# Longer rows in the loads of a graph convolution's adjacency, with x and u in four parts, on eight cores

## The chip, the cores and the metric

The kernel runs on all 8 cores of one Trainium2 chip. Each core has its own TensorE (PE), VectorE (DVE), ScalarE (ACT), GpSimd (POOL), SyncE (SP), its on-chip memory and 16 DMA engines. The cores exchange nothing. The metric is the device time of the slowest core, in microseconds (us).

## The reference, cut to what matters

```python
# x: 8192 x 64, adj: 8192 x 8192, u: 8192 x 64, all float32
keep = (u >= 0.1)
x_drop = x * keep / 0.9
h = x + adj @ x_drop
out = (h - mean(h, axis=-1)) / sqrt(var(h, axis=-1) + 1e-5)
```

The matrix adj is 256 MiB, and every element of it is used once. Each core computes 1024 of the 8192 rows of the result, so it reads 32 MiB of adj and all of x and u (4 MiB together).

## The kernel before, in words

The 8192 columns of adj are taken as 64 tiles of 128 (`TILES`), the core's 1024 rows as 8 blocks of 128 (`BLOCKS`). The host packs adj transposed, so that a load brings, for each of the 128 partitions, one contiguous row of numbers, and one load is one contiguous piece of HBM. A tile of one block is 512 bytes of such a row.

`GROUPS` (L34) is the whole plan of the work. The blocks are taken in three groups of 4, 3 and 1. Each group goes over all 64 tiles, cut into chunks, and a chunk is one DMA, with one semaphore of its own:

- Group 0, 4 blocks: 16 chunks of 4 tiles. A row is 4 x 4 x 512 B = 8 KB, a load 1 MiB.
- Group 1, 3 blocks: 10 chunks of 6 tiles and one of 4. A row is 9 KB (the last 6 KB), a load 1152 KB.
- Group 2, 1 block: 9 chunks of 12, 12, 11, 9, 7, 5, 4, 3 and 1 tiles. Rows go from 6 KB down to 0.5 KB.

x and u come in 8 parts of 8 tiles (`PARTS`, `PART_TILES`, L30 and L31). A part holds x of its tiles and then u of its tiles, so that a row is 8 x 64 x 4 B x 2 = 4 KB and a load 512 KB.

`sync_program` (L128) issues all loads from one queue, SP's, in the order of use. In group 0 a part of x and u is issued ahead of the chunk that begins with its first tile (L131 to L134), then the chunk (L140). The on-chip buffer `adj_ring` has 40960 columns a partition: group 0 fills the first 32768, group 2 the last 8192, and group 1 goes over group 0's place again. So ahead of each of its chunks SP waits on `adj_used` (L138) until PE is through with every chunk of group 0 that begins below the new one's last column. Groups 0 and 2 wait for nothing, but all of it is one queue, in order.

`vector_program` (L219) makes x_drop in place of u, part by part: a compare and multiply (L224), then a multiply by 1/0.9 (L229), after which it raises `drop_ready`. Later it copies the sums of a group out of PSUM (L235), adds x (L240) and does the normalization (L247 to L261), with ACT's square root between (L168).

`tensor_program` (L171) waits for a chunk (L198) and, in group 0, for the part's x_drop (L202), and does one product for each tile (L175): the tile of x_drop is the stationary operand, the chunk's columns of adj move, so that 4 blocks are 512 columns, 3 are 384 and one is 128. Each product is two records of MATMUL and two of LDWEIGHTS. The sum comes out transposed, and `turn_back` (L178) turns it with products of 128 x 64 (L182), after the first chunk of the next group. In group 2 the last two chunks (`DIRECT_CHUNKS`, 4 tiles) are multiplied the other way round (L207), straight into the place of the turned sum. The last output is stored by SP (L143), the earlier 7 blocks' by ACT (L165).

Of the kernel before, what the change touches and what calls it, by code (L numbers as in the profile page):

```python
# [21 lines left out]
D = 64  # L22
P = 128
TILES = N // P
# [2 lines left out]
EPS = 1e-5  # L27


PARTS = 8  # L30
PART_TILES = TILES // PARTS  # L31


GROUPS = [(4, [4] * 16), (3, [6] * 10 + [4]), (1, [12, 12, 11, 9, 7, 5, 4, 3, 1])]  # L34
LAST = len(GROUPS) - 1

DIRECT_CHUNKS = 2
FIRST_BLOCK = [sum(blocks for blocks, _ in GROUPS[:g]) for g in range(len(GROUPS))]
CHUNKS_BEFORE = [sum(len(chunks) for _, chunks in GROUPS[:g]) for g in range(len(GROUPS))]

assert sum(blocks for blocks, _ in GROUPS) == BLOCKS and GROUPS[LAST][0] == 1
assert all(sum(chunks) == TILES for _, chunks in GROUPS)


RING_FIRST = [0, 0, GROUPS[0][0] * P * TILES]
RING = RING_FIRST[LAST] + GROUPS[LAST][0] * P * TILES


def chunks_of(group):

    blocks, counts = GROUPS[group]
    start = FIRST_BLOCK[group] * P * N
    return [(sum(counts[:i]), count, RING_FIRST[group] + sum(counts[:i]) * blocks * P,
             start + sum(counts[:i]) * blocks * P * P) for i, count in enumerate(counts)]


def first_group_chunks_under(columns):

    return sum(at < columns for _, _, at, _ in chunks_of(0))


def build(nc, xu, adj, out):
# [4 lines left out]
    with ExitStack() as ctx:  # L67
        def sb(name, shape):
            return ctx.enter_context(nc.sbuf_tensor(name, shape, fp32))
# [4 lines left out]
        def sem(name):  # L74
            return ctx.enter_context(nc.semaphore(name))
# [3 lines left out]
        x_and_u = sb("x_and_u", [P, 2 * TILES * D])  # L79
# [13 lines left out]

        xu_loaded = [sem(f"xu_loaded{i}") for i in range(PARTS)]
        adj_loaded = [[sem(f"adj_loaded{g}_{i}") for i in range(len(counts))] for g, (_, counts) in enumerate(GROUPS)]
# [6 lines left out]
        drop_ready = sem("drop_ready")  # L102
# [8 lines left out]
        out_stored = sem("out_stored")  # L111

        def part_cols(part):
            first = part * 2 * PART_TILES * D
            return slice(first, first + PART_TILES * D), slice(first + PART_TILES * D, first + 2 * PART_TILES * D)

        def x_tile(t, tiles=1):
            first = part_cols(t // PART_TILES)[0].start + t % PART_TILES * D
            return x_and_u[:, first:first + tiles * D]

        def drop_tile(t):
            first = part_cols(t // PART_TILES)[1].start + t % PART_TILES * D
            return x_and_u[:, first:first + D]

        def group_cols(g):
            return slice(FIRST_BLOCK[g] * D, (FIRST_BLOCK[g] + GROUPS[g][0]) * D)

        def sync_program(sp):  # L128
            for g, (blocks, _) in enumerate(GROUPS):
                for i, (before, count, at, first) in enumerate(chunks_of(g)):  # L130
                    if g == 0 and before % PART_TILES == 0:  # L131
                        part = before // PART_TILES
                        cols = slice(part * 2 * PART_TILES * D, (part + 1) * 2 * PART_TILES * D)
                        sp.dma_start(x_and_u[:, cols], xu[part]).then_inc(xu_loaded[part], 16)  # L134
                    width = count * blocks * P
                    if g == 1:

                        sp.wait_ge(adj_used, first_group_chunks_under(at + width))  # L138
                    block = adj[first:first + width * P].rearrange("(p c) -> p c", p=P)
                    sp.dma_start(adj_ring[:, at:at + width], block).then_inc(adj_loaded[g][i], 16)  # L140

            sp.wait_ge(normed_ready, LAST + 1)
            sp.dma_start(out[:, group_cols(LAST)], normed[:, group_cols(LAST)]).then_inc(out_stored, 16)  # L143

            sp.wait_ge(out_stored, 16 * 2)
# [25 lines left out]
        def tensor_program(pe):  # L171
            def transposed_product(g, t, at, first, last):
                half = t % 2
                cols = GROUPS[g][0] * P
                return nc.tensor.matmul(acc[g][half * D:(half + 1) * D, 0:cols], drop_tile(t),  # L175
                                        adj_ring[:, at:at + cols], start=first, stop=last)

            def turn_back(g):  # L178

                pe.wait_ge(acc_copied, g + 1)  # L180
                for b in range(GROUPS[g][0]):
                    last = nc.tensor.matmul(back[g][:, b * D:(b + 1) * D], acc_sb[:, b * P:(b + 1) * P], twofold[:],  # L182
                                            start=(g < LAST), stop=(g < LAST))
                if g < LAST:
                    last.then_inc(back_ready, 1)


            pe.wait_ge(twofold_ready, 1)
            for g, (blocks, counts) in enumerate(GROUPS):
                direct = len(counts) - (DIRECT_CHUNKS if g == LAST else 0)  # L190
                turned = sum(counts[:direct])
                if g == LAST:

                    turn_back(g - 1)
                    nc.tensor.matmul(back[g][:, 0:D], identity[:], x_tile(FIRST_BLOCK[g]), start=True, stop=False)  # L195
                for i, (before, count, at, _) in enumerate(chunks_of(g)):

                    pe.wait_ge(adj_loaded[g][i], 16)  # L198
                    for t in range(before, before + count):
                        if g == 0 and t % PART_TILES == 0:  # L200

                            pe.wait_ge(drop_ready, t // PART_TILES + 1)  # L202
                        column = at + (t - before) * blocks * P
                        if i < direct:
                            last = transposed_product(g, t, column, t < 2, t >= turned - 2)
                        else:
                            last = nc.tensor.matmul(back[g][:, 0:D], adj_ring[:, column:column + P], drop_tile(t),  # L207
                                                    start=False, stop=(t == TILES - 1))
                    if i < direct:
                        last.then_inc(adj_used, 1)  # L210
                    elif i == len(counts) - 1:
                        last.then_inc(back_ready, 1)
                    if 0 < g < LAST and i == 0:
                        turn_back(g - 1)
                    if g == LAST and i == direct:

                        turn_back(g)

        def vector_program(dve):  # L219
            for i in range(PARTS):  # L220
                x_cols, u_cols = part_cols(i)

                dve.wait_ge(xu_loaded[i], 16)
                nc.vector.scalar_tensor_tensor(out=x_and_u[:, u_cols], in0=x_and_u[:, u_cols], scalar=P_DROP,  # L224
                                               in1=x_and_u[:, x_cols], op0=ALU.is_ge, op1=ALU.mult
                                               ).then_inc(kept_ready, 1)

                dve.wait_ge(kept_ready, i + 1)
                nc.vector.tensor_scalar(x_and_u[:, u_cols], x_and_u[:, u_cols], 1.0 / (1.0 - P_DROP), None,  # L229
                                        ALU.mult).then_inc(drop_ready, 1)  # L230
            for g, (blocks, counts) in enumerate(GROUPS):
# [6 lines left out]
                if g < LAST:  # L238
                    rows = summed[:, 0:blocks * D]
                    nc.vector.tensor_tensor(rows, back[g][:, 0:blocks * D], x_tile(FIRST_BLOCK[g], blocks),  # L240
                                            ALU.add).then_inc(sum_ready, 1)

                    dve.wait_ge(sum_ready, g + 1)
                else:
                    rows = back[g][:, 0:D]
# [19 lines left out]
                dve.wait_ge(normed_ready, g + 1)  # L265

        sync_program(nc.sync)
        gpsimd_program(nc.gpsimd)
        scalar_program(nc.scalar)
        tensor_program(nc.tensor)  # L270
        vector_program(nc.vector)

# [34 lines left out]
```

## Time and profile before

| what | us |
|---|---|
| time, median of 3 runs (all: 124.02, 125.18, 125.25) | 125.18 |
| the profiled execution's own time | 124.35 |
| span of its slowest core, core 6, first to last instruction | 123.0 |
| spans of all cores | 121.7 to 123.0 |
| PE busy on core 6 | 70.4 |
| DVE busy on core 6 | 16.1 |

The profiled execution took 1.35 us more than the span of its slowest core: what lies before the first and after the last instruction. All rows shown are of core 6 where no other is named. Bandwidths count 1 GB/s as 10^9 bytes a second, so that 1 MiB is 1.049 MB.

### The profile page before, as it was taken

What the parts mean: (1) busy time and instruction counts of PE and PEld (TensorE: products, weight loads), DVE (VectorE), ACT (ScalarE), POOL (GpSimd) and SP (SyncE); (2) the same over time, 40 slices, a digit from 0 to 9 for tenths busy, and PEclk for the clock granted to TensorE, in tenths of its full rate; (3) what the DMA queues carried; (4) which work ended last, traced back from release to release, by engine and by line L of the source; (5) the groups of instructions that cost most, each with busy time, mean ns of one, the idle gap of its engine ahead of it and who ended that gap; (6) DMA issues with size and microseconds to landing.
All of it is one profiled execution on the core that took longest, in us unless ns stands there. A gap on an engine that the chain in (4) does not pass through costs nothing.

```text
span 123.0 us, 939 instructions; the slowest of 8 cores (121.7 to 123.0 us)
## 1 busy us (share of the span) xinstructions
PE 70.4 (57%) x402; PEld 27.1 (22%) x402; DVE 16.1 (13%) x48; ACT 2.2 (2%) x4; POOL 1.1 (1%) x8
## 2 busy tenths in 40 slices
PE   0008924565369852466428869555676544978790
PEld 0002110111102110011102125211122211457690
DVE  0300200301203002030030104300000000044002
ACT  0000000000000000000000001400000000000000
POOL 3000000000000000000000000000000000000000
PEclk9999999999955899999995999999999999999999
DMA  2989999999999999999999999999999999999911
GB/s 75 264 266 280 354 312 298 354 340 356 352 266 378 333 354 344 297 385 328 332 356 340 312 342 357 336 336 324 342 354 324 311 315 328 342 363 316 299 54 61
DMA packets 6627, 38.06 MB, mean 309 GB/s; under 512 B 864, under 2 KB 1248, under 8 KB 3296
## 3 DMA queue, kind: packets, MB, share of 16 engines
q1 hardware_dynamic: 6480, 37.78, 92.8%
q10 hardware_dynamic: 144, 0.23, 0.5%
q8 instruction: 3, 0.05, 0.1%
HBM read 37.75 MB, written 0.26 MB: 309 GB/s over the span
## 4 chain that ended last, share of the span: by engine, by line
DMA 51%; SPq 37%; PE 8%; issue 1%; DVE 1%; ACT 0%
DMA adj_ring<-adj_chunks 51%; SPq L140 28%; SPq L134 9%; PE acc L175 7%; PE back L207 1%; DVE normed L261 0%; ACT std L168 0%; DVE stats L247 0%; PE back L182 0%; DVE mean_var L252 0%; DVE rstd L256 0%
## 5 line engine op out<-in xcount | busy, mean ns | idle before, releaser
L175 PE MATMUL acc<-adj_ring,x_and_u 128*64 128x512 f32 (+2 forms) x376 | 67.1, 496 | 49.0 <-DMA adj_ring<-adj_chunks 49.0
L175 PEld LDWEIGHTS acc<-adj_ring,x_and_u 128*64 128x64 f32 x376 | 24.0, 142 | 90.7 <-DMA adj_ring<-adj_chunks 62.0
L224 DVE SCALAR_TENSOR_TENSOR x_and_u<-x_and_u 128x512 f32<-128x512 f32 x8 | 5.5, 692 | 54.2 <-DMA x_and_u<-xu 54.2
L235 DVE COPY acc_sb<-acc 128x512 f32<-128x512 f32 (+2 forms) x3 | 1.5, 514 | 42.4 <-PE acc L175 42.4
L229 DVE TENSOR_SCALAR x_and_u<-x_and_u 128x512 f32<-128x512 f32 x8 | 3.4, 426 | 0.3
L182 PE MATMUL back<-twofold,acc_sb 128*128 128x64 f32 x16 | 2.4, 281 | 0.7 <-DVE acc_sb L235 0.7
L168 ACT ACT_TABLE_LOAD x1 | 1.3, 1283 | 76.6 <-DVE mean_var L252 76.6
L182 PEld LDWEIGHTS back<-twofold,acc_sb 128*128 128x128 f32 x16 | 2.0, 191 | 2.0 <-DVE acc_sb L235 1.4
L261 DVE TENSOR_SCALAR normed<-summed,mean_var,rstd 128x64 f32<-128x64 f32 x7 | 1.7, 309 | 0.1
L168 ACT ACTIVATE std<-mean_var,eps 128x4 f32<-128x4 f32 (+2 forms) x3 | 0.9, 296 | 42.2 <-DVE mean_var L252 42.2
L240 DVE TENSOR_TENSOR summed<-back,x_and_u 128x256 f32<-128x256 f32 (+1 forms) x2 | 0.8, 392 | 5.0 <-PE back L182 5.0
L207 PE MATMUL back<-x_and_u,adj_ring 128*128 128x64 f32 x8 | 1.3, 281 | 0.0
L247 DVE BATCH_NORM_STATS2 stats<-summed 128x6 f32<-128x64 f32 x7 | 1.1, 214 | 0.1
L207 PEld LDWEIGHTS back<-x_and_u,adj_ring 128*128 128x128 f32 x8 | 1.0, 191 | 0.2 <-DMA adj_ring<-adj_chunks 0.2
L252 DVE BATCH_NORM_AGGREGATE mean_var<-stats 128x2 f32<-128x6 f32 x8 | 0.9, 161 | 0.1
L256 DVE RECIPROCAL rstd<-std 128x4 f32<-128x4 f32 (+2 forms) x3 | 0.5, 172 | 2.4 <-ACT std L168 2.4
L195 PE MATMUL back<-x_and_u,identity 128*128 128x64 f32 x2 | 0.4, 275 | 0.0
L247 DVE BATCH_NORM_STATS2 stats<-back 128x6 f32<-128x64 f32 x1 | 0.2, 231 | 0.9 <-PE back L207 0.9
L261 DVE TENSOR_SCALAR normed<-back,mean_var,rstd 128x64 f32<-128x64 f32 x1 | 0.3, 343 | 0.0
L155 POOL TENSOR_TENSOR twofold<-identity 128x64 f32<-128x64 f32 x1 | 0.3, 319 | 0.1
L195 PEld LDWEIGHTS back<-x_and_u,identity 128*128 128x128 f32 x2 | 0.3, 192 | 0.0
L151 POOL TENSOR_SCALAR_AFFINE_SELECT identity<-identity 128x128 f32<-128x128 f32 x1 | 0.3, 293 | 0.2 <-POOL identity L149 0.2
(6 smaller groups left out, 0.7 us busy)
## 6 DMA issues: line engine op xcount, KB each, us to landing
adj_ring<-adj_chunks SPq DMA_DIRECT2D x16, 1024.0 KB, 28.3
adj_ring<-adj_chunks SPq DMA_DIRECT2D x10, 1152.0 KB, 34.9
x_and_u<-xu SPq DMA_DIRECT2D x8, 512.0 KB, 25.8
adj_ring<-adj_chunks SPq DMA_DIRECT2D x3, 768.0 KB, 35.0
adj_ring<-adj_chunks SPq DMA_DIRECT2D x1, 704.0 KB, 33.6
adj_ring<-adj_chunks SPq DMA_DIRECT2D x1, 576.0 KB, 32.8
adj_ring<-adj_chunks SPq DMA_DIRECT2D x1, 448.0 KB, 30.6
adj_ring<-adj_chunks SPq DMA_DIRECT2D x1, 320.0 KB, 27.6
```

What stands on the lines that cost most here:

```text
L134: sp.dma_start(x_and_u[:, cols], xu[part]).then_inc(xu_loaded[part], 16)
L140: sp.dma_start(adj_ring[:, at:at + width], block).then_inc(adj_loaded[g][i], 16)
L168: nc.scalar.activation(std[:, 0:blocks], mean_var[:, 0:blocks, 1], ACT.Sqrt, bias=eps[:]).then_inc(std_ready, 1)
L175: return nc.tensor.matmul(acc[g][half * D:(half + 1) * D, 0:cols], drop_tile(t), adj_ring[:, at:at + cols], start=first, stop=last)
L182: last = nc.tensor.matmul(back[g][:, b * D:(b + 1) * D], acc_sb[:, b * P:(b + 1) * P], twofold[:], start=(g < LAST), stop=(g < LAST))
L207: last = nc.tensor.matmul(back[g][:, 0:D], adj_ring[:, column:column + P], drop_tile(t), start=False, stop=(t == TILES - 1))
L224: nc.vector.scalar_tensor_tensor(out=x_and_u[:, u_cols], in0=x_and_u[:, u_cols], scalar=P_DROP, in1=x_and_u[:, x_cols], op0=ALU.is_ge, op1 ...
L229: nc.vector.tensor_scalar(x_and_u[:, u_cols], x_and_u[:, u_cols], 1.0 / (1.0 - P_DROP), None, ALU.mult).then_inc(drop_ready, 1)
L235: nc.vector.tensor_copy(acc_sb[:, 0:blocks * P], acc[g][:, 0:blocks * P]).then_inc(acc_copied, 1)
L247: last = nc.vector.bn_stats(stats[:, b, :], rows[:, b * D:(b + 1) * D])
L252: last = nc.vector.bn_aggr(mean_var[:, b, :], stats[:, b, :])
L261: last = nc.vector.tensor_scalar(normed[:, block * D:(block + 1) * D], rows[:, b * D:(b + 1) * D], mean_var[:, b, 0:1], rstd[:, b:b + 1], ...
```

## The change

Three things change, all in how the loads are cut. The arithmetic, the order of the tiles, the on-chip buffers and group 2 stay.

- Group 0 has 6 chunks of 4, 4, 8, 16, 16 and 16 tiles in place of 16 of 4: rows of 8, 8, 16, 32, 32 and 32 KB, loads of 1, 1, 2, 4, 4 and 4 MiB.
- Group 1 has 5 chunks of 20, 20, 12, 8 and 4 tiles in place of 11: rows of 30, 30, 18, 12 and 6 KB.
- x and u come in 4 parts of 8, 8, 16 and 32 tiles in place of 8 of 8: rows of 4, 4, 8 and 16 KB. So DVE's two operations run 4 times each, over 512, 512, 1024 and 2048 columns.

The host packs the same bytes to fit.

```diff
-PARTS = 8
-PART_TILES = TILES // PARTS
-GROUPS = [(4, [4] * 16), (3, [6] * 10 + [4]), (1, [12, 12, 11, 9, 7, 5, 4, 3, 1])]
+PART_TILES = [8, 8, 16, 32]
+PARTS = len(PART_TILES)
+PART_FIRST = [sum(PART_TILES[:i]) for i in range(PARTS)]
+PART_OF = [i for i, tiles in enumerate(PART_TILES) for _ in range(tiles)]
+GROUPS = [(4, [4, 4, 8, 16, 16, 16]), (3, [20, 20, 12, 8, 4]), (1, [12, 12, 11, 9, 7, 5, 4, 3, 1])]
...
         def part_cols(part):
-            first = part * 2 * PART_TILES * D
-            return slice(first, first + PART_TILES * D), slice(first + PART_TILES * D, first + 2 * PART_TILES * D)
+            first, middle = 2 * PART_FIRST[part] * D, (2 * PART_FIRST[part] + PART_TILES[part]) * D
+            return slice(first, middle), slice(middle, first + 2 * PART_TILES[part] * D)
...
                 for i, (before, count, at, first) in enumerate(chunks_of(g)):
-                    if g == 0 and before % PART_TILES == 0:
-                        part = before // PART_TILES
-                        cols = slice(part * 2 * PART_TILES * D, (part + 1) * 2 * PART_TILES * D)
-                        sp.dma_start(x_and_u[:, cols], xu[part]).then_inc(xu_loaded[part], 16)
+                    if g == 0 and before in PART_FIRST:
+                        part = PART_FIRST.index(before)
+                        cols = slice(2 * before * D, 2 * (before + PART_TILES[part]) * D)
+                        block = xu[cols.start * P:cols.stop * P].rearrange("(p c) -> p c", p=P)
+                        sp.dma_start(x_and_u[:, cols], block).then_inc(xu_loaded[part], 16)
...
-                        if g == 0 and t % PART_TILES == 0:
-                            pe.wait_ge(drop_ready, t // PART_TILES + 1)
+                        if g == 0 and t in PART_FIRST:
+                            pe.wait_ge(drop_ready, PART_OF[t] + 1)
```

SP's queue after the change, in order (xu: a part of x and u; a: a chunk of group 0, b of group 1, c of group 2): xu0, a0, a1, xu1, a2, xu2, a3, xu3, a4, a5, b0 to b4, c0 to c8. That is 24 loads in place of 44. The waits of L138 come out as: b0 for a0 to a2, b1 for a0 to a3, b2, b3 and b4 for a0 to a4.

## Rows read from the trace of the kernel before

**Rows 1.** The page: 40 slices of the span, then the DMA queues
```profile
PEclk9999999999955899999995999999999999999999
DMA  2989999999999999999999999999999999999911
GB/s 75 264 266 280 354 312 298 354 340 356 352 266 378 333 354 344 297 385 328 332 356 340 312 342 357 336 336 324 342 354 324 311 315 328 342 363 316 299 54 61
DMA packets 6627, 38.06 MB, mean 309 GB/s; under 512 B 864, under 2 KB 1248, under 8 KB 3296
q1 hardware_dynamic: 6480, 37.78, 92.8%
```

**Rows 2.** The chain that ended last, its end: start us, us, what
```profile
82.77 32.81 DMA adj_ring<-adj_chunks
...
115.62 3.25 PE acc L175 x50
```

**Rows 3.** Waits, SP's queue, and issues by size
```profile
SPq L140 <- PE acc L175: 16.7, 7, 8.0
...
adj_ring<-adj_chunks SPq DMA_DIRECT2D x16, 1024.0 KB, 28.3
adj_ring<-adj_chunks SPq DMA_DIRECT2D x10, 1152.0 KB, 34.9
```

**Rows 4.** Windows of two cores: PE, PEld, DVE, ACT, POOL, PEclk, DMA share, GB/s
```profile
core 4: us, PE busy (x) PEld busy (x) DVE busy (x) ACT busy (x) POOL busy (x), PEclk, DMA share, GB/s
20.00:60.00 40.00, 21.79 (x80) 5.24 (x80) 5.59 (x10) 0.00 (x0) 0.00 (x0) 0.93 1.00 338
66.00:100.00 34.00, 22.72 (x120) 8.24 (x116) 3.26 (x15) 1.58 (x2) 0.00 (x0) 0.96 1.00 329
...
core 6: us, PE busy (x) PEld busy (x) DVE busy (x) ACT busy (x) POOL busy (x), PEclk, DMA share, GB/s
20.00:60.00 40.00, 21.90 (x80) 5.12 (x80) 5.59 (x10) 0.00 (x0) 0.00 (x0) 0.91 1.00 338
66.00:100.00 34.00, 22.54 (x120) 8.19 (x116) 3.26 (x15) 1.58 (x2) 0.00 (x0) 0.97 1.00 334
104.00:110.00 6.00, 4.50 (x30) 2.34 (x30) 0.70 (x2) 0.00 (x0) 0.00 (x0) 1.00 0.98 342
```

**Rows 5.** DMA packets of windows 20:60, 66:100, 104:110 and 110:116
```profile
DMA packets 2259, 13.52 MB, mean 338 GB/s; under 512 B 249, under 2 KB 249, under 8 KB 971
...
DMA packets 1394, 11.37 MB, mean 334 GB/s; under 512 B 159, under 2 KB 159, under 8 KB 159
...
DMA packets 383, 2.05 MB, mean 342 GB/s; under 512 B 43, under 2 KB 43, under 8 KB 383
...
DMA packets 655, 1.92 MB, mean 319 GB/s; under 512 B 73, under 2 KB 145, under 8 KB 655
```

**Rows 6.** Timeline of PE: start us, us, line, xcount, idle before
```profile
37.11 3.68 PE L175 MATMUL acc<-adj_ring,x_and_u 128*64 128x512 f32 x8 [1.35 <-DMA adj_ring<-adj_chunks]
...
56.48 1.94 PE L175 MATMUL acc<-adj_ring,x_and_u 128*64 128x512 f32 x8 [1.94 <-DMA adj_ring<-adj_chunks]
...
65.07 5.18 PE L175 MATMUL acc<-adj_ring,x_and_u 128*64 128x512 f32 x16 [2.89 <-DMA adj_ring<-adj_chunks]
...
104.76 3.45 PE L175 MATMUL acc<-adj_ring,x_and_u 128*64 128x384 f32 x20 [1.88 <-DMA adj_ring<-adj_chunks]
...
109.98 2.84 PE L175 MATMUL acc<-adj_ring,x_and_u 128*64 128x128 f32 x48
...
113.20 1.52 PE L175 MATMUL acc<-adj_ring,x_and_u 128*64 128x128 f32 x22 [0.39 <-DMA adj_ring<-adj_chunks]
115.62 3.25 PE L175 MATMUL acc<-adj_ring,x_and_u 128*64 128x128 f32 x50 [0.89 <-DMA adj_ring<-adj_chunks]
```

**Rows 7.** Groups by line: DVE on x and u
```profile
L224 DVE SCALAR_TENSOR_TENSOR x_and_u<-x_and_u 128x512 f32<-128x512 f32 x8 | 5.5, 692 | 54.2 <-DMA x_and_u<-xu 54.2
L229 DVE TENSOR_SCALAR x_and_u<-x_and_u 128x512 f32<-128x512 f32 x8 | 3.4, 426 | 0.3
```

More of the change, by code:

```diff
@@ L113, in part_cols @@
         def part_cols(part):
-            first = part * 2 * PART_TILES * D
-            return slice(first, first + PART_TILES * D), slice(first + PART_TILES * D, first + 2 * PART_TILES * D)
+            first, middle = 2 * PART_FIRST[part] * D, (2 * PART_FIRST[part] + PART_TILES[part]) * D
+            return slice(first, middle), slice(middle, first + 2 * PART_TILES[part] * D)
         def x_tile(t, tiles=1):
-            first = part_cols(t // PART_TILES)[0].start + t % PART_TILES * D
+            first = part_cols(PART_OF[t])[0].start + (t - PART_FIRST[PART_OF[t]]) * D
             return x_and_u[:, first:first + tiles * D]
         def drop_tile(t):
-            first = part_cols(t // PART_TILES)[1].start + t % PART_TILES * D
+            first = part_cols(PART_OF[t])[1].start + (t - PART_FIRST[PART_OF[t]]) * D
             return x_and_u[:, first:first + D]
@@ L286 @@
         order = np.roll(np.arange(TILES), -core * BLOCKS)
-        both = np.stack([x_by_tile[order], u_by_tile[order]]).reshape(2, PARTS, PART_TILES, P, D)
-        xu = np.ascontiguousarray(both.transpose(1, 3, 0, 2, 4)).reshape(PARTS, P, 2 * PART_TILES * D)
+        both = np.stack([x_by_tile[order], u_by_tile[order]])
+        xu = np.empty(2 * TILES * P * D, x.dtype)
+        for first, tiles in zip(PART_FIRST, PART_TILES):
+            part = both[:, first:first + tiles].transpose(2, 0, 1, 3)
+            xu[2 * first * P * D:2 * (first + tiles) * P * D].reshape(part.shape)[...] = part
         mine = adj_by_tile[order[:BLOCKS]][:, order]
```

## The prediction

> **What bounds the kernel now.** I read the page's slices first, because they show whether one thing is busy throughout. The DMA digits are 9 from the third slice to the 38th, and the bandwidth there lies mostly between 300 and 360 GB/s [rows 1]. The chain that ended last says the same: its last long piece is a load of adj until 115.6 us, and behind it stand 3.25 us of PE's products [rows 2], then the turn, the normalization and the store, up to 123.0. So the time is a stream of 37.78 MB plus a tail of some 7 us. PE is not the bound: in group 0 a chunk of 4 tiles takes it 1.94 us, and it stood idle 1.94 us before that one, waiting for the load [rows 6]. To shorten the kernel, the stream must go faster, or the tail must get shorter. The tail's loads (group 2) are not touched.
>
> Next I asked whether the DMA engines ever run dry because SP issues too late. SP waited 16.7 us for PE in all [rows 3], but a load of 1 MiB landed 28.3 us after its issue, and one of 1152 KB 34.9 us after [rows 3]. At 338 GB/s that is 9.6 MB and 11.7 MB queued at the engines. No wait of SP (8.0 us at most) used that up, and the DMA share is 0.98 to 1.00 in each window [rows 4]. Issuing earlier can therefore gain nothing.
>
> What is left is the rate at which busy engines draw. Here the trace holds a natural experiment, since rows have different lengths in different stages. I leave out the packets under 512 B (they come at 16 per load and carry no data) and divide the others into the bytes [rows 5]:
> - 20 to 60 us, rows of 8 and 4 KB: 2259 - 249 = 2010 rows for 13.52 MB, 149 per MB, 40 / 13.52 = 2.96 us per MB.
> - 66 to 100 us, rows of 9 KB: 1235 rows for 11.37 MB, 109 per MB, 2.99 us per MB.
> - 104 to 110 us, rows of about 6 KB: 340 rows for 2.05 MB, 166 per MB, 2.93 us per MB.
> - 110 to 116 us, rows of about 3 KB: 582 rows for 1.92 MB, 303 per MB, 3.13 us per MB.
>
> The first three differ by 2%, and in the wrong order for the change: the longest rows have the lowest rate. It is so on the other cores too: core 4 goes from 338 to 329 GB/s between the first two windows, core 6 from 338 to 334 [rows 4]. I read this as a limit on bytes that lies beyond the DMA engines, which are merely kept busy by waiting for it.
>
> **A limit beside the Trainium skill.** All windows above lie at 329 to 343 GB/s [rows 4]. The HBM Reference of the Trainium skill, section Access, says that the two cores of a pair share their memory and that with both streaming each gets about 358 GB/s. By that figure (the page's, and an estimate) 37.78 MB would need no less than 105.5 us; the trace's stream lies below it, as it should, and whatever the rows, no more than a few per cent could be had.
>
> **The change part by part.**
>
> *Fewer, longer rows.* Rows removed: in x and u 8 x 128 become 4 x 128 (512 fewer), in group 0 16 x 128 become 6 x 128 (1280 fewer), in group 1 11 x 128 become 5 x 128 (768 fewer); 2560 in all, of 5632. Rows of 12 to 32 KB occur nowhere in the trace, so I bound their price from both sides. For a gain: from 104:110 to 110:116 the price rises by 0.198 us per MB for 137 rows more per MB, 0.00145 us a row, and 2560 rows fewer would save 3.7 us. For a loss: from 20:60 to 66:100 it rises by 0.031 us per MB for 40 rows less, 0.0008 us a row, and the change would cost 2.0 us; with core 4's 338 and 329 (2.96 and 3.04 us per MB) 5.1 us. I take 0. The two windows nearest to the new loads are the ones with long rows, and they show no gain from length; but 1% between two stages is too little to build a loss on.
>
> *Fewer loads.* 20 instructions of SP go (44 loads become 24), with 320 completion packets. SP's queue is far ahead, so this is worth 0.
>
> *The waits of b0 to b4 on `adj_used`.* A larger chunk is freed later, so I check each against the queue. a2 ends the first 5 MiB of the stream, so b0's wait is over in the first 25 us or so. a3 ends the first 10 MiB; before, these had landed at 37.1 us [rows 6] (the eighth chunk, behind 2 MiB of x and u). With 16 tiles at 1.94 us for 4 PE is through at 44.9, and b1 goes out. a4 ends 16 MiB; before, 16.5 MiB had landed at 56.5 us [rows 6], so it lands at about 55 and is used up at 62.8, when b2, b3, b4 and then group 2 can go. At that time the engines still hold the end of a5 and 7.9 MB of b0 and b1, which at 338 GB/s last until about 91 us. The latest wait has 28 us of cover; it costs 0. Were the cover gone, each microsecond late would be one of the total.
>
> *PE waits longer for bigger chunks.* Inside the stream this is hidden, since PE needs half of the time of the loads. It matters where group 1 ends. Its last bytes landed before at about 106.6 (20 matmuls from 104.76, the last 8 of them of the last chunk), and PE ended at 108.21 [rows 6]. The end of the new b4 lands at the same time. At 334 GB/s b4 (0.79 MB) takes 2.4 us, b3 4.7 us, b2 7.1 us, so b3 lands at 104.2, b2 at 99.5, b1 at 92.4. A tile of 3 blocks costs 3.45 / 10 = 0.345 us and b1, b2, b3, b4 cost 6.9, 4.1, 2.8 and 1.4 us: PE ends b1 at 99.3, b2 at 103.6, b3 at 107.0, b4 at 108.4, 0.2 us later than before. Behind it the 48 matmuls of group 2 end 0.2 us later, and the next two waits for loads have 0.39 and 0.89 us of idle before them [rows 6], which take it up: 0.
>
> *DVE.* 8 pairs of 692 and 426 ns become 4 of more columns [rows 7]. Even in proportion to the columns the last pair (2048, four times 512) takes 4.5 us, and its part lands some 12 us ahead of the chunk a4 that needs it: 0.
>
> The sum is 0 on the profiled execution's 124.35 us. The runs have a median of 125.18; I put the forecast midway, at 124.8.
>
> **Rivals.**
>
> *Longer rows draw faster.* For it speaks 110:116, where short rows cost 0.2 us a MB more, and that single slices reach 378 and 385 GB/s [rows 1]. Against it: the three windows with rows of 6 to 9 KB, and that 110:116 is also the end of the stream. It gives -3.7 us at the full price, 121.1, and -1.8 at half of it, 123.0, which I take. The page DMA: Bandwidth & Descriptors of the Trainium skill backs this rival: its section Bandwidth asks for loads of 1 MiB or more and lists 341 GB/s for 1 MB against 425 for 16 MB, with one core of the pair streaming. By those figures (an estimate from that page alone) loads of 4 MiB would draw well above the 338 seen here; the trace has 1152 KB loads no faster than the mixture of 1 MiB and 512 KB.
>
> *Longer rows draw slower.* This ends on the other side. Mechanism: the 16 engines read side by side, and with rows of 32 KB their places lie four times as far apart as with 8 KB, all at powers of two; the 9 KB window's lower rate on both cores [rows 4] would be its first sign. Place: group 0 and group 1, 20 to 105 us. Price: 2.0 us by core 6 and 5.1 by core 4; I take 2.5, since core 6 is the slowest, which gives 127.3. It decides from a mean rate 4 GB/s below before. The same page, section Latency and other measured facts, reports that copies lose rate where the rows of a tile lie a large power of two apart, from 207 GB/s at 512 KiB to 103 at 4 MiB. By that rule rows 32 KB apart are far from the harmful spacing, and the engines' places somewhat nearer; no run here shows it.
>
> *PE at the lower clock late in group 1.* Eight matmuls took 3.68 us at 37.1 where the granted clock was 5 tenths, and 1.94 elsewhere [rows 1, 6]. Long bursts could meet such a stretch at the end. If b3 and b4 (4.1 us) take 3.9 us more, PE ends group 1 at 112.3, the 48 matmuls of 2.84 us and those of 1.52 and 3.25 us behind them at about 120.4 in place of 118.9: +1.5, 126.3.
>
> *SP starves the engines*, if the queue takes fewer of the large loads than I think: some 2 to 3 us, 127.
>
> *The rows are split again on their way to the engines*, so that the change doesn't do what it says: no change, 124.8.
>
> **How the numbers follow.** Forecast, the stream's rate unchanged: 0.42. Faster rows 0.28, slower rows 0.18, PE's clock 0.05, starving 0.03, split rows 0.04. A measurement of this kernel tells about 1% from no change. Faster by over 1% is most of the second (0.25) and a spread of the forecast's own (0.04): 0.29. Slower: 0.15 of the third, 0.05 and 0.02 of the next, 0.04 of the forecast's spread: 0.26. Within 1%: 0.45. The range takes in 4/5 of the gain's full price and most of the loss: 121.8 to 127.8; the forecast's own range is 123.6 to 126.0.
>
> **What would show it.** Right: packets of the SP queue near 3600 (6480 less 2560 rows and 320 completions), a rate of 333 to 343 GB/s from 20 to 100 us, DMA digits of 9 throughout, the last product of group 1 ending within 1 us of 108.2, no SP wait after 65 us but the last. Wrong: a rate above 345 or below 330 GB/s in that window, or a gap in the DMA digits.

## The result and the profile after

| | median us | lowest to highest | runs |
|---|---|---|---|
| before | 124.31 | 123.3 to 125.47 | 22 |
| changed | 125.09 | 124.02 to 127.91 | 22 |

The ratio of changed to before is 1.0045 (95% interval 1.0023 to 1.0067): slower by some 0.56 us, which is less than I said one could tell from no change, and yet clear of zero with so many runs. The ratio leaves out executions in a slower state that every kernel here sometimes falls into (4 of the 22 of the changed kernel), and the medians do not, so these lie further apart (0.78 us). The forecast was 124.8 and no change: the time lies inside the range, and the change is small but real, where I had none. The profiled execution took 124.27 us, with a span of 123.0 us on its slowest core, now core 1; the rows below are of that core.

The page's slices and its DMA queues, to be set beside [rows 1]:

```profile
PE   0009802930009990004995498069938999989990
PEclk9999997699555899755599999976995599999999
DMA  4999999999979999999989998999999999999620
GB/s 129 225 338 272 394 325 320 373 341 341 341 261 362 362 325 352 330 352 341 368 309 324 320 350 310 360 340 340 336 304 334 328 345 310 332 346 337 209 84 11
DMA packets 3747, 38.06 MB, mean 310 GB/s; under 512 B 544, under 2 KB 928, under 8 KB 2208
q1 hardware_dynamic: 3600, 37.78, 92.5%
```

The rows were not split: 3600 packets, as counted. The DMA engines look as busy as before, and the bandwidth looks the same. The 7 in slice 12 is no gap: the views book a packet's time and bytes where it begins, and a packet of 32 KB took 1.5 us, so that on core 1 the stretch from 31 to 34 us reads a share of 1.16 and the one from 34 to 37 reads 0.81. What looks different is PE: its work comes in blocks with gaps of 0 between them, and the granted clock is at its lower level in more slices. Three views show what became of the waits. First who kept SP waiting [rows 3], then the timeline of PE [rows 6], then two windows [rows 4]:

```profile
SPq L145 <- PE acc L180: 58.6, 3, 19.9
```
```profile
36.98 8.89 PE L180 MATMUL acc<-adj_ring,x_and_u 128*64 128x512 f32 x32 [11.18 <-DMA adj_ring<-adj_chunks]
57.06 9.09 PE L180 MATMUL acc<-adj_ring,x_and_u 128*64 128x512 f32 x32 [11.18 <-DMA adj_ring<-adj_chunks]
...
92.83 17.29 PE L180 MATMUL acc<-adj_ring,x_and_u 128*64 128x384 f32 x88 [2.57 <-DMA adj_ring<-adj_chunks]
...
111.90 6.77 PE L180 MATMUL acc<-adj_ring,x_and_u 128*64 128x128 f32 x120
```
```profile
20.00:60.00 40.00, 16.86 (x56) 5.07 (x58) 5.44 (x4) 0.00 (x0) 0.00 (x0) 0.72 1.02 342
66.00:100.00 34.00, 23.81 (x110) 9.27 (x110) 3.26 (x15) 1.58 (x2) 0.00 (x0) 0.85 0.98 334
```

SP's waits grew from 16.7 to 58.6 us and cost nothing: the DMA share stays at 1.02 and 0.98. a3 and a4 arrived at 37.0 and 57.1. From b1's arrival at 92.83 PE ran 88 matmuls without a break until 110.12, where I had 108.4, and then the 120 of group 2, again without a wait for a load. On this core the end looks as if PE set it. That was my first theory.

A measure for this theory can be read from the records of single packets: the time from the landing of the last packet of adj to the end of PE's last product. In the kernel before it is 1.58 to 1.62 us on all eight cores. In the changed kernel it is 1.57 to 1.63 us on seven cores, and 2.10 on core 1. So PE was late by 0.5 us on core 1 alone, and on the other seven the stream of loads still set the end.

### The profile page after: what moved, and what is told of

Its sections match the earlier page's. It is cut to its first block, busy times and chain, and to the rows that moved or that the text cites. A ratio compares the mean times of both kernels' runs of the same rounds, so it can differ in the third digit from the quotient of the medians.

```text
span 123.0 us, 907 instructions; the slowest of 8 cores (120.1 to 123.0 us)
## 1 busy us (share of the span) xinstructions
PE 71.7 (58%) x402; PEld 30.2 (25%) x402; DVE 14.8 (12%) x40; ACT 2.2 (2%) x4; POOL 1.1 (1%) x8
## 4 chain that ended last, share of the span: by engine, by line
DMA 65%; PE 29%; SPq 2%; DVE 1%; issue 1%; ACT 0%; DVEq 0%
DMA adj_ring<-adj_chunks 65%; PE acc L180 27%; SPq L139 1%; SPq L145 1%; PE back L187 1%; PE back L212 1%; DVE acc_sb L240 0%; DVE normed L266 0%; ACT std L173 0%; DVE stats L252 0%; PE back L200 0%; DVE mean_var L257 0%; DVE rstd L261 0%; DVEq L239 0%
## 5 line engine op out<-in xcount | busy, mean ns | idle before, releaser
L180 PE MATMUL acc<-adj_ring,x_and_u 128*64 128x512 f32 (+2 forms) x376 | 68.4, 526 | 47.5 <-DMA adj_ring<-adj_chunks 47.5
L180 PEld LDWEIGHTS acc<-adj_ring,x_and_u 128*64 128x64 f32 x376 | 27.1, 154 | 87.4 <-DMA adj_ring<-adj_chunks 44.5
L229 DVE SCALAR_TENSOR_TENSOR x_and_u<-x_and_u 128x512 f32<-128x512 f32 (+2 forms) x4 | 4.9, 1226 | 40.1 <-DMA x_and_u<-xu 40.1
L234 DVE TENSOR_SCALAR x_and_u<-x_and_u 128x512 f32<-128x512 f32 (+2 forms) x4 | 2.8, 693 | 0.1
```

## The experiments

Every kernel was timed against the kernel before, on the same chip and in the same session, with 9 to 12 runs each in the comparison (6 for short_rows). The chips differ by 2%, so only ratios are compared. A second number helps where the ratio's interval is wide: the mean of the spans of all eight cores over those runs, less the same mean of the kernel before (its standard error is 0.06 to 0.13 us).

### Is PE late?

long_g0, the changed kernel with group 1's loads as before:

```diff
-GROUPS = [(4, [4, 4, 8, 16, 16, 16]), (3, [20, 20, 12, 8, 4]), (1, [12, 12, 11, 9, 7, 5, 4, 3, 1])]
+GROUPS = [(4, [4, 4, 8, 16, 16, 16]), (3, [6] * 10 + [4]), (1, [12, 12, 11, 9, 7, 5, 4, 3, 1])]
```

> The changed kernel with group 1's loads as before (rows of 9 KB); x, u and group 0 keep the long rows. Theory A, PE late: in the changed kernel the 44 tiles behind b1's landing at 92 us take at least 15.2 us of products, so group 1 ends on PE, at a mean of 108.5 us over the cores against 107.4 before, and PE waits for no load behind it. With group 1's small chunks back, PE ends group 1 at 107.4 (within 0.4), the waits inside group 2 return (about 0.9 us a core), and the ratio to before is 0.999 to 1.002. Theory B, long rows make the cores' streams end unevenly: 21 of the 33.6 MB that were re-cut are still long, so the ratio stays at 1.003 and the spread of the cores' spans at about 0.8 us.

Measured: 1.0056 (1.0028 to 1.0084), mean span +0.65 us. The loss is all here, with the small chunks of group 1 back and PE late nowhere at its end (1.62 to 1.67 us from the last landing to PE's last product, on all cores).

long_g1, the kernel before with `(3, [20, 20, 12, 8, 4])` in its `GROUPS`:

> The kernel before with only group 1's loads changed, to 20, 20, 12, 8 and 4 tiles (rows of 30, 30, 18, 12 and 6 KB). Theory A: the whole loss is here: ratio 1.003 to 1.006, PE ends group 1 at about 108.5 us (mean over the cores), gaps in group 2 near 0. Theory B: a third of the loss, ratio 1.001 to 1.002.

Measured: 1.0004 (0.9978 to 1.0029), mean span +0.25 us. The 30 KB rows and PE's larger pieces together cost at most a part of the loss: nothing by the ratio, and by the mean span less than half of what long_g0 lost on the same chip.

Then the same pair with less work for PE. light_before and light_after add to the product loop, in the kernel before and in the changed one, lines that leave out two of three products of group 1, so that its result is incomplete:

```diff
                     for t in range(before, before + count):
+                        if g == 1 and 2 <= t < TILES - 2 and t % 3 != 2:
+                            continue
```

> The kernel before, with the products of group 1 left out for two tiles of three (group 1's result is incomplete); all loads stay. PE is then late nowhere in group 1. Theory A: since the kernel before was hardly bound by PE there, ratio 0.996 to 1.000. Theory B says the same; it is the comparison for the next run.

> The changed kernel with the same products of group 1 left out as in light_before; all loads stay, so the stream is the changed kernel's. Theory A: PE is no longer late, so the loss is gone and the ratio is that of light_before within 0.2%. Theory B: the stream itself ends later on the slowest core, so the ratio is 0.4% above light_before's, and the spread of the cores' spans stays at 0.8 us against 0.4.

Measured: light_before 1.003 (1.0 to 1.0061), light_after 1.0067 (1.0034 to 1.01); mean spans +0.44 and +0.78 us. With two thirds of group 1's products gone, light_after is still slower than the kernel before, by more than the changed kernel was. From the last landing to PE's last product it has 1.60 to 2.01 us, 1.70 in the mean of the cores against 1.61 before, so PE's lateness is less than 0.1 us of the 0.78. PE's lateness is therefore not what makes the change slower; the first theory fell. The distance between the two light kernels (0.37%) says little by itself, since their intervals overlap. light_before was expected at 0.996 to 1.000 and was slower than that. Its windows (core 2) and its PE timeline show what PE did:

```profile
80.00:95.00 15.00, 5.60 (x18) 1.18 (x16) 0.09 (x1) 0.00 (x0) 0.00 (x0) 0.51 1.00 329
95.00:105.00 10.00, 4.18 (x12) 0.58 (x8) 0.00 (x0) 0.00 (x0) 0.00 (x0) 0.50 0.98 330
105.00:110.00 5.00, 3.14 (x9) 0.63 (x9) 0.56 (x1) 0.00 (x0) 0.00 (x0) 0.50 1.01 334
```
```profile
111.85 8.29 PE L175 MATMUL acc<-adj_ring,x_and_u 128*64 128x128 f32 x120
```

PE had 18 matmuls from 80 to 95 us and 12 in the next 10. It was granted the lower of its two levels (0.50) from 80 us on, began group 2 at 111.85 and ran its 120 matmuls for 8.29 us with no wait. This core caught up (1.60 us from the last landing to PE's last product), but on four others this time was 2.16 to 2.81 us, and the mean over the cores, 2.05, is 0.44 above the kernel before: as much as the mean span of light_before had grown. So a PE that does less can be late too, and taking work away is no clean test of lateness; what carries is long_g0 and the time from the last landing.

### Which of the long rows?

xu4_only has the new `PART_TILES` and all chunks as before. a6_xu8 has group 0 as changed, group 1 as before, and x and u in 8 parts:

```diff
-PART_TILES = [8, 8, 16, 32]
+PART_TILES = [8] * 8
...
-                    if g == 0 and before in PART_FIRST:
-                        part = PART_FIRST.index(before)
-                        cols = slice(2 * before * D, 2 * (before + PART_TILES[part]) * D)
+                    for part in [p for p in range(PARTS) if g == 0 and before <= PART_FIRST[p] < before + count]:
+                        cols = slice(2 * PART_FIRST[part] * D, 2 * (PART_FIRST[part] + PART_TILES[part]) * D)
```

> The kernel before with only x and u in four parts of 8, 8, 16 and 32 tiles (rows of 4, 4, 8 and 16 KB); all chunks of adj as before. What is open is which part of the long rows of group 0 and x, u made long_g0 0.56% slower. Theory L, long rows draw slower: 4 MB of the 21 MB are re-cut, so the ratio is 1.000 to 1.002. Theory X, the order matters (the last 2 MB of x and u come ahead of tiles 32 to 63 in one piece): ratio 1.004 to 1.006, all of it here.

> Group 0 in 6 chunks (rows of 8, 8, 16, 32, 32 and 32 KB) while x and u stay in 8 parts of 8 tiles, each issued ahead of the chunk in which its first tile lies; group 1 as before. Theory L: ratio 1.003 to 1.006, nearly all of the loss. Theory X: ratio within 0.2% of 1.

Measured: 0.9964 (0.9936 to 0.9992) and 1.0015 (0.9981 to 1.005); mean spans -0.30 and +0.19 us. The order of x and u is not the cause by itself: there the kernel gains. Theory L, a cost of length, had allowed 1.000 to 1.002 and 1.003 to 1.006; both measured ratios lie below, though the interval of a6_xu8 reaches into its range. The two parts together (-0.11 us) do not add up to long_g0's +0.65 either. xu4_only was run once more.

> xu4_only once more. Its 0.9964 speaks for a gain from fewer rows in x and u (512 rows fewer, 64 completions): by the price that short_rows gave (2.2 us a core for 3456 rows and 624 completions more, 0.0006 us each) they are worth 0.3 us, ratio 0.997. If it was noise: 1.000.

Measured: 0.9986 (0.9957 to 1.0015), mean span -0.12 us. The gain has the same sign, and this run alone doesn't tell it from nothing.

short_rows goes the other way, with `GROUPS = [(4, [2] * 32), (3, [3] * 21 + [1]), ...]` and x and u in 8 parts:

> The kernel before with the chunks of groups 0 and 1 halved: 32 of 2 tiles (rows of 4 KB) and 21 of 3 tiles and one of 1 (4.5 KB). Theory L: the rate falls steadily with the length of a row, so rows of half the length are faster: ratio 0.996 to 0.999. A cost for each row would show the other way: 3456 rows more at 0.0005 to 0.0014 us are 1.7 to 4.8 us, ratio 1.014 to 1.04. A threshold (only rows far above 9 KB are slower) gives 1.000.

Measured: 1.0212 (1.0173 to 1.025), mean span +2.22 us. This was a miss for theory L, and in the lower half of what a price for each row had allowed (1.014 to 1.04). The completions added are 432 (27 loads of 16), not the 624 that the expectation of xu4_b names. A row less is worth 2.22 / 3456 = 0.00064 us at this end of the scale, if loads and completions are counted in; another 0.4 us of the time came outside the span. The windows from 20 to 64 us show it in the rate, 329 to 336 GB/s on the eight cores against 337 to 342 in the kernel before. Core 0 of short_rows:

```profile
20.00:64.00 44.00, 28.64 (x90) 6.26 (x88) 6.71 (x12) 0.00 (x0) 0.00 (x0) 0.83 0.99 331
```

So fewer rows gain, and something else in group 0 takes more than that back. The suspicion was the other half of my rival "Longer rows draw slower": places in HBM a power of two apart. rows_30k_g0 is long_g0 with group 0 in chunks of 4, 4, 8, 15, 15, 15 and 3 tiles (and the issue loop of a6_xu8, with 4 parts); after_30k is the same with group 1 as in the changed kernel.

> As long_g0, but group 0 in chunks of 4, 4, 8, 15, 15, 15 and 3 tiles, so that the long rows are 30 KB and their starts no power of two apart (the part of x and u for tiles 32 to 63 goes ahead of the second chunk of 15). Theory P, places a power of two apart cost the rate: ratio back within 0.2% of 1. Theory L, the length itself: ratio 1.004 to 1.006 as long_g0 had.

Measured: 1.0005 (0.9973 to 1.0037), mean span -0.19 us. Its parts had been measured on two chips, so the next three stood side by side on one. long_g0_b and after_b repeat long_g0 and the changed kernel unaltered.

> long_g0 once more, since its 1.0056 and the parts' results (xu4_only 0.9964, a6_xu8 1.0015, together 0.9979) came from two chips whose times before differ by 1.9% and don't add up. If the parts add, the ratio here is 0.996 to 1.001; if the two together cost what neither costs alone, 1.004 to 1.007 again.

> The changed kernel once more, beside the others of this call. From the 22 runs on record: ratio 1.002 to 1.007. If what happens depends on the chip, it moves with long_g0_b.

> The changed kernel with group 0 in chunks of 4, 4, 8, 15, 15, 15 and 3 tiles (rows of 30 KB in place of 32 KB). Theory P, places a power of two apart cost the rate: 0.4% below after_b. Theory L or a chip's own behaviour: within 0.2% of after_b.

| kernel | ratio | interval | mean span, us |
|---|---|---|---|
| long_g0_b | 1.0029 | 0.9992 to 1.0065 | +0.28 |
| after_b | 1.0015 | 0.9985 to 1.0046 | +0.02 |
| after_30k | 0.9987 | 0.9958 to 1.0016 | -0.35 |

The direction was as theory P has it, with 0.28% between the last two. But their intervals overlap and the tiles were cut differently too, so this did not settle it. Note that the changed kernel's own loss is not resolved in this repeat.

### The distance alone

A load can leave a hole behind each row in HBM: the row's length, the chunks, the waits and the bytes stay, and only the distance of the rows changes.

```diff
+def row_pad(group, count):
+    return 512 if group == 0 and count == 16 else 0
...
-                    block = adj[first:first + width * P].rearrange("(p c) -> p c", p=P)
-                    sp.dma_start(adj_ring[:, at:at + width], block).then_inc(adj_loaded[g][i], 16)
+                    pitch = width + row_pad(g, count)
+                    block = adj[first:first + pitch * P].rearrange("(p c) -> p c", p=P)
+                    sp.dma_start(adj_ring[:, at:at + width], block[:, 0:width]).then_inc(adj_loaded[g][i], 16)
```

pad_32k puts this into the changed kernel. pitch32_30k puts it into after_30k with `count == 15`, pad_8k into the kernel before with 256 numbers of padding for all of group 0. after_30k_b is after_30k again. The 512 are numbers of 4 bytes, so 2 KB; the 256 are 1 KB.

> The changed kernel, with the rows of its three chunks of 16 tiles still 32 KB long but 34 KB apart in HBM (2 KB of padding that no load reads). Theory P, rows a power of two apart cost the rate: 0.3 to 0.5% below the changed kernel, ratio to before 0.996 to 0.999. Theory L, the length costs: as the changed kernel, 1.0015 to 1.005.

> after_30k with its three chunks of 15 tiles still 30 KB long but 32 KB apart in HBM. Theory P: the loss of the changed kernel comes back, 0.3 to 0.5% above after_30k. Theory L: as after_30k, 0.998 to 1.000.

> after_30k once more, beside the two with padding: ratio 0.996 to 1.001 (it was 0.9987).

> The kernel before with the 8 KB rows of group 0 lying 9 KB apart. If theory P holds for 8 KB too, ratio 0.996 to 0.998; if it begins only with 32 KB, 1.000 within 0.2%.

| kernel | rows of its long chunks: length, distance | ratio | interval | mean span, us |
|---|---|---|---|---|
| pad_32k | 32 KB, 34 KB | 0.9974 | 0.9945 to 1.0004 | -0.46 |
| pitch32_30k | 30 KB, 32 KB | 1.0068 | 1.0041 to 1.0094 | +0.77 |
| after_30k_b | 30 KB, 30 KB | 0.9995 | 0.9965 to 1.0025 | -0.19 |
| pad_8k | 8 KB, 9 KB | 1.0013 | 0.9982 to 1.0043 | -0.07 |

The second and the third differ in nothing but the distance and the holes that make it, and by 0.96 us of mean span; their intervals don't overlap. The holes are not the cause: pad_32k has them too and is faster, and pad_8k has them at no cost. The first and the changed kernel differ in the same way with rows of 32 KB, though in different sessions: 0.9974 against 1.0045 (from 1.0023) and, in the repeat, 1.0015, with mean spans of -0.46 and +0.02 us (the difference has a standard error of 0.15). Rows 32 KB apart are slower at either length, and at 8 KB the distance does nothing that these runs can tell. Windows of core 1, first of after_30k_b, then of pitch32_30k, then of pad_32k:

```profile
20.00:64.00 44.00, 25.55 (x76) 7.24 (x76) 5.44 (x4) 0.00 (x0) 0.00 (x0) 0.67 1.00 340
```
```profile
20.00:64.00 44.00, 23.07 (x76) 6.69 (x76) 5.44 (x4) 0.00 (x0) 0.00 (x0) 0.73 1.01 335
```
```profile
20.00:64.00 44.00, 23.54 (x80) 6.76 (x80) 5.44 (x4) 0.00 (x0) 0.00 (x0) 0.75 1.01 349
```

The DMA share is 1.00 or 1.01 in all three, and the rate is what moves. Over the eight cores the means are 340.9, 337.9 and 346.3 GB/s, with 339.5 in the kernel before and 340.9 in the changed one. These windows must be read with care, since a packet counts where it begins: the mean shares are 1.000, 1.008 and 1.014, with 1.000 and 1.014 in the other two. For each unit of share that is 340.9, 335.4 and 341.6 GB/s, with 339.5 before and 336.3 in the changed kernel. So even single executions show the loss.

The mean time of one packet of the three long chunks of group 0 shows it more directly, over the eight cores of each profiled execution:

| kernel | length, distance | ns a packet | 16 engines, GB/s |
|---|---|---|---|
| changed | 32 KB, 32 KB | 1573 | 333 |
| a6_xu8 | 32 KB, 32 KB | 1593 | 329 |
| pad_32k | 32 KB, 34 KB | 1541 | 340 |
| pad_32k_b | 32 KB, 34 KB | 1541 | 340 |
| pitch32_30k | 30 KB, 32 KB | 1476 | 333 |
| after_30k_b | 30 KB, 30 KB | 1454 | 338 |

These six ran on chips on which the kernel before takes 124.3 us. The three long chunks take some 35 us of the stream, so 1.5% between the last two is about 0.5 us (an estimate). That is half of the 0.96 us between them; where the other half arises is open.

### A version that is faster

pad_32k_b repeats pad_32k. pad_32k_g1_9k has group 1 as before, `(3, [6] * 10 + [4])`.

> pad_32k once more, as the version of the change that should beat the kernel before: ratio 0.995 to 0.999 (it was 0.9974).

> pad_32k with group 1's chunks as before (6 tiles, rows of 9 KB), 768 rows more. If fewer rows are worth 0.0006 us each, 0.5 us above pad_32k_b (ratio 0.999 to 1.003). If PE's lateness at the end of group 1 eats that, or 30 KB rows gain nothing there (long_g1 gave 1.0004), equal to pad_32k_b within 0.2%.

Measured: 0.9969 (0.9938 to 0.9999), mean span -0.55 us, and 0.9947 (0.9914 to 0.998), -0.61 us. Both beat the kernel before. Their intervals end close to 1, and pad_32k's own just includes it (1.0004); the mean spans of the three, -0.46, -0.55 and -0.61 us, agree. What group 1's long rows do is within these intervals; that they gain 0.5 us is not borne out.

## Why the prediction missed

*What bounds the kernel* held: the stream of loads, with the engines kept busy. The rate from 20 to 60 and from 66 to 100 us was 342 and 334 GB/s, inside the 333 to 343 that I gave.

*Fewer, longer rows, taken at 0* is the step that failed. It was not zero but two terms with opposite signs, and together they measured +0.56 us. My bounds held both, and I had read the trace as evidence that neither was there. For the gain I had the price of 0.00145 us a row at the upper end; short_rows gave 0.00064 for rows added. For rows removed it is less: by that price 2560 would be worth 1.6 us, and the padded version, which removes them with no long rows 32 KB apart, gained 0.46 and 0.55 us. Part of the gain can be seen: from 20 to 112 us a DMA engine stood without a packet for 0.92 us in the kernel before (mean of engines and cores), 0.30 in the changed one, and 1.58 in short_rows. The loss was the rival "Longer rows draw slower", to which I gave 0.18, at a price of 2.5 us. Its mechanism was right in one half: the distance at a power of two costs, 0.96 us of mean span between pitch32_30k and after_30k_b. That the engines' places in memory are what meets is not shown. The other half, length, was wrong, and so was what I took for its first sign: rows of 30 KB draw no slower than those of 8 and 9 KB. The 338 against 334 GB/s of two stages [rows 4] was no measure of either term: from 66 to 100 us the same loads of group 1 (9 KB rows) drew 333 GB/s in the profiled execution of the kernel before and 340 in that of pad_32k_g1_9k (means of eight cores). The prediction had drawn on the Trainium skill, DMA: Bandwidth & Descriptors, section Latency and other measured facts, to call rows 32 KB apart far from the harmful spacing. That page has losses at row distances of 512 KiB and more, and the full rate back with 4 KiB of padding. In direction the runs agree with it, since 2 KB of padding took the loss away; but they put the onset lower, with 1573 ns against 1541 a packet at 32 KB.

*Longer rows draw faster*, the opposite rival, was right in its sign as well, and short rows are where it shows. I had named the evidence for it, 110 to 116 us, and set it aside as the end of the stream.

*Fewer loads*: 3600 packets, as counted. *The waits of b0 to b4*: a3 at 37.0 (I had 37.1), a4 at 57.1 (55), b1 at 92.8 (92.4), and the queue did not run dry. PE was through with a4 at 66.2 and not at 62.8, so SP's last wait for it ended past the 65 that I had named as a sign; it still had its cover. *DVE*: right, nothing waited for it.

*PE at the end of group 1*: I had it 0.2 us later than before. On this core it was 1.9 us later than the 108.21 of [rows 6], and the mean over the cores of the two profiles is 1.1 us later, because the 44 tiles behind b1 leave PE no idle time and the clock was at 5 tenths in two slices there. That is the rival "PE at the lower clock", which came true and cost 0.5 us on core 1 and nothing on the other seven, since the last loads land as late as PE's catching up lasts. Its price of 1.5 us was also summed wrongly: the turn between the groups, 1.8 us from 108.21 to 109.98 [rows 6], was left out, and with it the same terms give 2.8.

*Starving* and *split rows* did not happen.

Three readings in the prediction were off without effect on the forecast. The DMA digit of the third slice is 8 and not 9 [rows 1]. The windows of [rows 4] lie at 329 to 342 GB/s, and the one from 110 to 116 at 319 [rows 5]. And what it cites for the 358 GB/s stands in the Trainium skill's HBM Reference under Specifications (TRN2).

What stays open: why a distance of 32 KB costs. That it has to do with where the rows lie in HBM is shown; which part of the memory they meet in is not. 16 KB was not tried by itself (one chunk of group 0 and one part of x and u have such rows), 64 KB not at all. Open too is why xu4_only and a6_xu8 do not add up to long_g0. The slowest core stood 1.14 us above the mean of its run in the changed kernel and 1.21 in after_b, against 0.95 to 1.01 before, but 0.84 to 1.25 in the other kernels with long rows, in no order of their length or distance; that the cores end less evenly is not shown.

## What to carry to other kernels

Where one stream of loads sets the time, a change in the shape of the loads has a gain and a loss of a few tenths of a per cent each, and the windows of one profiled execution did not show either at a glance: give each term its own experiment and many runs, compare means over all cores, and look at the mean time of one packet. When rows are made longer, look at their distance in HBM as well as at their length, and pack them so that long rows are not 32 KB apart; here the changed kernel was 0.45% and 0.15% slower than the kernel before, and with 2 KB of unread padding 0.3% faster, twice. Don't read a term as zero because two stages of the same kernel agree within a per cent.

## What the hardware showed that I had not expected

- Rows of 30 KB lying 32 KB apart were slower than the same rows lying 30 KB apart by 0.96 us in 124, at a DMA share of 1.00 or 1.01, with 1476 ns a packet against 1454.
- Rows of 8 KB lying 8 or 9 KB apart: no difference (1.0013, 0.9982 to 1.0043).
- PE's granted clock was 0.50 from 80 to 110 us in light_before, when a third of group 1's products was left to do (18 matmuls in 15 us). With the same products left, but behind larger loads, it was 0.68 to 0.77 in light_after.
- The views count a packet where it begins, and with packets of 1.5 us a window of 44 us read a share of 1.014, with the rate too high in proportion.
- The same kernel takes 124.3 us on some chips and 126.6 to 127.1 on others.
